# Keys-values product in the middle of a step, the state brought up to date one step later, two row buffers

### What does this kernel compute?

```python
h = _layernorm(x) * (1 + ca) + sa
vp = _ln(h, in_ln_w, in_ln_b) @ W_in                 # 128 -> 512
v, p = jnp.split(vp, 2, axis=-1)
q = softmax(to_heads(_ln(h, q_ln_w, q_ln_b) @ Wq + bq))
k = softmax(to_heads(_ln(h, k_ln_w, k_ln_b) @ Wk + bk))
k = (1 - smear) * k + smear * k_prev                 # k_prev: the position before
q, k = q / s, k / s
attn = tril(einsum('bhid,bhjd->bhij', q, k) * mask)  # mask: exp(-slope * distance) in 8 heads, 1 in 8
norm = 1 / (attn.sum(-1) + eps)
o = einsum('bhij,bhjd->bhid', attn * norm, v)
x = x + ga * _ln(silu(p) * o @ W_out)
h = _layernorm(x) * (1 + cb) + sb
top_logits, top_idx = top_k(h @ Wg.T, 2)             # 2 of 8 experts for each row
top_w = softmax(top_logits)
x = x + gb * sum over the two of top_w * (gelu(h @ W1[e].T + b1[e]) @ W2[e].T + b2[e])
```

### Which lines change?

- TensorE forms the keys-values product after the values products 0 and 2 of the same step, and before 1 and 3, instead of at the end of the step.
- VectorE makes the masked copy `own_kv` right after the query weights `qw`, ahead of the routing work and of the next keys `kf`. The decay and sum of `state` are done one step later, after the fourth masked block of scores, in `carry`.
- In the last chunk (the last 4 steps) the weighted keys, the product, its copy and the state are left out; no later chunk reads them.
- The buffers of routed rows and destinations, of which one was kept for the last chunk and the other served all the rest, alternate by chunk, each with its own semaphore.

The diff, without the list of semaphore names:

```diff
@@ -322,13 +322,13 @@
 
             return not isinstance(c, int) or c >= BEHIND
 
-        def last_chunk(g):
-
-            return int(isinstance(g, int) and g == NC - 1)
-
         def z_there(n):
 
             return not isinstance(n, int) or 4 * AHEAD <= n + 6 < NT
+
+        def carried(n):
+
+            return min(n, NT - B)
 
         heads = lambda ap: ap.rearrange("p (h f) -> p h f", f=DH)
 
@@ -395,7 +395,8 @@
 
             first_rows = [row_of(t) for t in range(4)]
             sp.wait_ge(s["padd"], 16 * (E + 1))
-            sp.wait_ge(s["c_sc"], 16 * 2 * NT)
+            for i in range(2):
+                sp.wait_ge(s[f"c_sc{i}"], 16 * NT)
             for u in range(RING):
                 fetch(u, u, 0, first_rows[u] if u < 4 else None)
             with sp.Fori(1, TURNS) as k:
@@ -448,7 +449,8 @@
                 until(act, s["sum"], n)
                 act.activation(ex[:, :], qk[:, :], ACT.Exp).then_inc(s["e"], 1)
                 until(act, s["pvp"], n + 1)
-                until(act, s["u"], n - 1)
+                until(act, s["u"], carried(n - 1))
+                until(act, s["o"], n - 1)
                 act.copy(vs[:, b % 2, :, 0:DH], heads(PV[:, 0:DE])).then_inc(s["vv"], 1)
                 until(act, s["sp"], n - 3)
                 act.copy(ps_[:, b, :], PV[:, DE:]).then_inc(s["vp"], 1)
@@ -483,10 +485,9 @@
 
             def rows_of(g):
 
-                if not last_chunk(g):
-                    until(act, s["c_sc"], 128 * g)
+                until(act, s[f"c_sc{g % 2}"], 128 * (g // 2))
                 until(act, s["n_af"], 4 * g + 7)
-                act.copy(rows_at[last_chunk(g)][:, :, :, 0:D],
+                act.copy(rows_at[g % 2][:, :, :, 0:D],
                          h_chunk(g).unsqueeze(2).to_broadcast([P, B, 2, D])).then_inc(s["c_r"], 1)
 
             def weigh(g):
@@ -643,12 +644,12 @@
 
             def send(g, i):
 
-                at, choice, b = last_chunk(g), i // B, i % B
+                at, choice, b = g % 2, i // B, i % B
                 if i == 0:
                     until(pool, s["c_di"], g + 1)
                 pool.indirect_dma_start(
                     X, bass.IndirectOffsetOnAxis(ap=desti[:, at, choice, b:b + 1], axis=0),
-                    rows_at[at][:, b, choice, :], None).then_inc(s["c_sc"], 16)
+                    rows_at[at][:, b, choice, :], None).then_inc(s[f"c_sc{g % 2}"], 16)
 
 
             SENDS = {(3, 0): (0,), (3, 1): (1, 2, 3), (0, 0): (4,), (0, 1): (5, 6, 7)}
@@ -667,10 +668,11 @@
 
             def step(c, b, first=False, last=False):
                 n = c * 4 + b
-                until(pool, s["kf"], n + 1)
-                until(pool, s["u"], n)
-                pool.tensor_tensor(heads(kw[:, :]), heads(kf[:, b % 2, 0:P]), bcast(cst[:, C_WK:C_WK + HD], DH),
-                                   ALU.mult).then_inc(s["kw"], 1)
+                if c < NC - 1:
+                    until(pool, s["kf"], n + 1)
+                    until(pool, s["u"], n)
+                    pool.tensor_tensor(heads(kw[:, :]), heads(kf[:, b % 2, 0:P]), bcast(cst[:, C_WK:C_WK + HD], DH),
+                                       ALU.mult).then_inc(s["kw"], 1)
                 sends(c, b, 0)
                 if not first:
                     gate(n - 1, (b - 1) % B)
@@ -845,7 +847,8 @@
                 until(dve, s["kb"], n * 16 - 48)
                 if isinstance(n, int) and n == 0:
                     dve.wait_ge(s["half_ok"], 2)
-                until(dve, s["u"], n - 1)
+                until(dve, s["u"], carried(n - 1))
+                until(dve, s["tk"], n - 1)
                 dve.tensor_tensor(kf[:, b % 2, :], k1[:, :], kp[:, b, :], ALU.add).then_inc(s["kf"], 1)
 
             def back(n, b):
@@ -872,6 +875,21 @@
                 mask = cst[:, C_MASK + 4 * j * P:C_MASK + 4 * (j + 1) * P].rearrange("p (h i) -> p h i", i=P)
                 dve.tensor_tensor(Pm[:, 4 * j:4 * j + 4, :], S[j % 2][:, :].rearrange("p (h i) -> p h i", i=P), mask,
                                   ALU.mult).then_inc(s["pm"], 1)
+
+            def carry(n, b):
+                until(dve, s["s1"], n + 1)
+                until(dve, s["o"], n + 1)
+                for half_ in range(2):
+                    own = state[:, b, 8 * half_:8 * half_ + 8, 0:VW]
+                    dve.scalar_tensor_tensor(own, own, cst[:, C_LAM + half_:C_LAM + half_ + 1],
+                                             own_kv[:, 8 * half_:8 * half_ + 8, :], ALU.mult, ALU.add).then_inc(s["st"], 1)
+
+            def products(n):
+                until(dve, s["u"], n + 1)
+                until(dve, s["st"], 2 * n)
+                dve.tensor_tensor(own_kv[:, :, :], M[:, 0:2 * HV].rearrange("p (h w) -> p h w", w=VW),
+                                  cst[:, C_BM:C_BM + 2 * HV].rearrange("p (h w) -> p h w", w=VW),
+                                  ALU.mult).then_inc(s["s1"], 1)
 
             def step(c, b, first=False, last=False):
                 n = c * 4 + b
@@ -888,8 +906,12 @@
                     front2(n + 1, nxt)
                 masked(n, 2)
                 masked(n, 3)
+                if 0 < n <= NT - B:
+                    carry(n - 1, (b - 1) % B)
                 if not last:
                     queries(n + 1, nxt)
+                if c < NC - 1:
+                    products(n)
                 if b == 1 and routed(c):
                     choose(c - BEHIND)
                 if b == 2 and routed(c):
@@ -897,17 +919,6 @@
                 if not last:
                     front3(n + 1, nxt)
                 statistics(n)
-
-                until(dve, s["u"], n + 1)
-                dve.tensor_tensor(own_kv[:, :, :], M[:, 0:2 * HV].rearrange("p (h w) -> p h w", w=VW),
-                                  cst[:, C_BM:C_BM + 2 * HV].rearrange("p (h w) -> p h w", w=VW),
-                                  ALU.mult).then_inc(s["s1"], 1)
-                until(dve, s["s1"], n + 1)
-                until(dve, s["o"], n + 1)
-                for half_ in range(2):
-                    own = state[:, b, 8 * half_:8 * half_ + 8, 0:VW]
-                    dve.scalar_tensor_tensor(own, own, cst[:, C_LAM + half_:C_LAM + half_ + 1],
-                                             own_kv[:, 8 * half_:8 * half_ + 8, :], ALU.mult, ALU.add).then_inc(s["st"], 1)
                 if b == 0 and routed(c):
                     take_logits(c - BEHIND)
 
@@ -990,14 +1001,13 @@
 
             def settle(g):
 
-                rows = rows_at[last_chunk(g)]
+                rows = rows_at[g % 2]
 
                 until(dve, s["c_e2"], g + 1)
                 dve.tensor_scalar_add(e3[:, :], e2[:, :], 1.0).then_inc(s["c_w"], 1)
                 dve.tensor_tensor(posr[:, :, :], posb[:, :, :],
                                   cst[:, C_REG:C_REG + E].unsqueeze(1).to_broadcast([P, B, E]), ALU.add).then_inc(s["c_pl"], 1)
-                if not last_chunk(g):
-                    until(dve, s["c_sc"], 128 * g)
+                until(dve, s[f"c_sc{g % 2}"], 128 * (g // 2))
                 until(dve, s["c_w"], 3 * g + 1)
                 dve.reciprocal(rows[:, :, 0, D], e3[:, :]).then_inc(s["c_w"], 1)
                 dve.tensor_copy(rows[:, :, :, D + 1].bitcast(I32), ids[:, :, :]).then_inc(s["c_id"], 1)
@@ -1014,7 +1024,7 @@
                 until(dve, s["c_pl"], 5 * g + 5)
                 until(dve, s["c_w"], 3 * g + 3)
                 until(dve, s["c_r"], g + 1)
-                dve.tensor_copy(desti[:, last_chunk(g), :, :], dest[:, :, :]).then_inc(s["c_di"], 1)
+                dve.tensor_copy(desti[:, g % 2, :, :], dest[:, :, :]).then_inc(s["c_di"], 1)
 
             dve.wait_ge(s["g1"], 2)
             front1(0, 0)
@@ -1233,8 +1243,8 @@
                 half_ = j // 2
                 lhsT = state[:, b, 4 * j:4 * j + 4, :].rearrange("p h w -> p (h w)")
                 oj = O[:, j * P:(j + 1) * P]
-                carried = qT[:, b % 2, P:] if half_ else qw[:, b % 2, :]
-                pe.matmul(oj, lhsT, carried, start=True, stop=False, skip_group_check=True)
+                rhs = qT[:, b % 2, P:] if half_ else qw[:, b % 2, :]
+                pe.matmul(oj, lhsT, rhs, start=True, stop=False, skip_group_check=True)
                 for i in range(4):
                     h = 4 * j + i
                     ins = pe.matmul(oj[32 * i:32 * i + VW, :], vs[:, b % 2, h, :], Pm[:, slot(h), :],
@@ -1244,7 +1254,7 @@
 
             def g_back(n):
                 until(pe, s["oc"], n + 1)
-                until(pe, s["s1"], n + 1)
+                until(pe, s["s1"], carried(n + 1))
                 until(pe, s["av"], n)
                 for j in range(4):
                     ins = pe.transpose(M[:, j * P:(j + 1) * P], oT[:, j, :], ident)
@@ -1268,6 +1278,14 @@
                 for i in range(2):
                     ins = pe.matmul(TA[:, 256:256 + D], gT[:, i, :], wo_sb[:, i, :], start=i == 0, stop=i == 1)
                 ins.then_inc(s["y"], 1)
+
+            def products(n, b):
```

(18 more changed lines are left out.)

### What does the profiler show before the change?

One profiled execution on the slowest core, in us unless ns is written; L12 is line 12 of the kernel. 1 busy time (PEld: TensorE's weight loads), 2 busy tenths in 40 slices (PEclk: granted clock), 3 DMA queues, 4 the chain that ended last, 5 costly groups with the idle time before them and its releaser, 6 DMA issues.

```text
span 659.9 us, 15388 instructions
## 1 busy us (share of the span) xinstructions
PE 518.1 (79%) x3971; PEld 364.2 (55%) x3972; DVE 469.4 (71%) x1609; ACT 296.0 (45%) x843; POOL 379.7 (58%) x558
## 2 busy tenths in 40 slices
PE   4485969899889889889879989871259999999900
PEld 3142535455456446446546546441159999999900
DVE  7748758787977976976987977824526666666638
ACT  1142436465555555464456454412126565655600
POOL 1212336565686586586587585566715666666645
PEclk9596979999998998997998998965559999999965
DMA  9000160000010010000000010000222222222166
GB/s 302 15 9 8 40 265 15 12 9 18 14 33 22 9 33 27 10 30 22 17 30 27 13 34 25 13 27 10 70 58 68 61 65 68 68 59 68 55 186 197
DMA packets 40732, 34.81 MB, mean 53 GB/s; under 512 B 6381, under 2 KB 37584, under 8 KB 40288
## 3 DMA queue, kind: packets, MB, share of 16 engines
q1 hardware_dynamic: 31696, 23.10, 12.3%
q0 software_dynamic: 4320, 8.47, 3.7%
q10 hardware_dynamic: 4656, 2.53, 1.3%
HBM read 18.72 MB, written 11.61 MB: 46 GB/s over the span
## 4 chain that ended last, share of the span: by engine, by line
POOL 30%; issue 26%; DVE 23%; PE 15%; DMA 3%; ACT 1%; SPq 1%; POOLq 1%; DVEq 0%; ACTq 0%
POOL expert_out L713 10%; POOL expert_in L649 6%; PE S L1221 3%; POOL nrs L610 3%; DVE Pm L873 3%; PE O L1237 2%; DVE nst L950 2%; PE O L1240 2%; POOL seen_p L712 2%; DMA kp<-k 2%; DVE qw L867 2%; POOL gg L666 2%; POOL np L625 1%; POOL y_all L638 1%; POOL k L598 1%
## 5 line engine op out<-in xcount | busy, mean ns | idle before, releaser
L564 ACT ACTIVATE Pm<-S,smallt 128x128 f32<-128x128 f32 x284 | 81.0, 368 | 77.1 <-PE S L1366 77.1
L713 POOL DMA_INDIRECT expert_out<-kp,state x71 | 72.9, 1026 | 36.2 <-issue 36.2
L873 DVE TENSOR_TENSOR Pm<-S,cst 128x512 f32<-128x512 f32 x128 | 82.2, 683 | 13.0 <-PE S L1221 11.0
L1221 PE MATMUL S<-qeo,kT 32*128 32x256 f32 x512 | 78.5, 424 | 0.0
L1366 PE MATMUL S<-zT_all 128*128 128x128 f32 x568 | 77.3, 280 | 0.0
L1366 PEld LDWEIGHTS S<-zT_all 128*128 128x128 f32 x568 | 70.7, 196 | 0.5
L610 POOL TENSOR_TENSOR nrs<-nve,half 128x4 f32<-128x4 f32 (+3 forms) x35 | 31.9, 910 | 61.5 <-DVE nve L957 61.2
L649 POOL DMA_INDIRECT expert_in<-work,desti x56 | 56.0, 1001 | 14.6 <-issue 13.6
L1105 DVE COPY zT_all<-w1T 128x512 f32 x71 | 30.4, 428 | 41.0 <-PE S L1366 26.3
L1240 PE MATMUL O<-Pm,vs 128*17 128x128 f32 x1024 | 57.4, 299 | 0.0
L1221 PEld LDWEIGHTS S<-qeo,kT 32*128 32x128 f32 x512 | 48.1, 196 | 14.9 <-issue 7.4
(11 more groups left out here) (224 smaller groups left out, 1216.7 us busy)
## 6 DMA issues: line engine op xcount, KB each, us to landing
state<-expert_in SPq DMA_DIRECT2D x71, 65.0 KB
kp<-k SPq DMA_DIRECT2D x32, 112.0 KB, 2.1
x_all<-in_x_dram SPq DMA_DIRECT2D x8, 256.0 KB, 6.5
w1T<-in_W1T_dram SPq DMA_DIRECT2D x1, 2048.0 KB, 8.8
w2T<-in_W2T_dram SPq DMA_DIRECT2D x1, 2048.0 KB, 14.1
y_all<-expert_out SPq DMA_DIRECT2D x8, 256.0 KB, 4.9
w1T<-expert_out SPq DMA_DIRECT2D x8, 256.0 KB, 5.4
out_dram<-x_all ACTq DMA_DIRECT2D x8, 256.0 KB, 2.6
```

The lines of the kernel that those rows point to most:

```text
L564: act.activation(hT[:, u % 2, k, :], S[u % 2][:, k * P:(k + 1) * P], ACT.Gelu, bias=smallt[:, bass.ds(e * 4 + k + SM_B1, 1)]).then_inc(s[" ...
L713: pool.indirect_dma_start(Y, bass.IndirectOffsetOnAxis(ap=xt[:, u, D + 1:D + 2].bitcast(I32), axis=0), ys[:, u, :], None, bounds_check=2 * ...
L873: dve.tensor_tensor(Pm[:, 4 * j:4 * j + 4, :], S[j % 2][:, :].rearrange("p (h i) -> p h i", i=P), mask, ALU.mult).then_inc(s["pm"], 1)
L1221: ins = pe.matmul(S[j % 2][:, half_ * 256:(half_ + 1) * 256], kT[r:r + 32, half_, :], qeo[r:r + 32, b % 2, half_, :, :], start=True, stop= ...
```

### How fast was the old version?

| | before |
|---|---|
| median of 3 runs (lowest to highest) | 659.53 us (655.45 to 659.94) |
| the profiled execution's own time | 661.79 us |
| its span in the profile | 659.9 us |
| mean granted TensorE clock (share of full) | 0.878 |
| PE (TensorE matmul) busy | 518.1 us, 79% |
| DVE (VectorE) busy | 469.4 us, 71% |
| POOL (GpSimd) busy | 379.7 us, 58% |
| ACT (ScalarE) busy | 296.0 us, 45% |

### What did the forecast say?

A loop from VectorE's keys through GpSimd, ScalarE and TensorE was taken as the bound. 4 us saved and 4 us lost cancel; the last chunk's 4 us and tail's 1 us leave 659.5 - 5 = 654.5 us, range 646 to 663.

### Faster or slower?

New time over old: 1.0077, so slower.

The changed kernel takes 661.88 us (median of 20 runs, 659.34 to 669.39), the kernel before 656.99 us in the same comparison (20 runs, 652.32 to 661.30). The ratio is 1.0077, 95% interval 1.0050 to 1.0103: the change costs about 5 us. The runs of the kernel before spread over 9 us, and the execution of it that was profiled (661.79 us) lies 4.8 us over its median, while the profiled one of the changed kernel (660.89 us) lies 1.0 us under its own. So the two spans, 659.9 and 659.1 us, must not be subtracted; the steps inside them can be compared.

A forecast was written before the change was run, and what follows sets the result against it.

The forecast's parts named there:

- The step that failed: At b = 1 and 2, without a VectorE gap, keys come perhaps 0.4 us later: 10 steps, 4 us back.
- strongest counter-case: b = 1 and 2 pay 1.5 us in 10 steps, less 5 us: 669 us; slower by over 1% had chance 0.15.
- The state's length: VectorE's state update, taken as 0.63 us, part of the 1.06 us put ahead of the keys.
- The idle 1.30 us at b = 3: VectorE's gap before the keys, also in unrouted chunks, can hold the moved work; about 0.3 us saved, some 15 steps: 4 us.
- The last chunk: Work disappears in its four steps: 1 us a step, 4 us, and 1 us for the tail.
- the tail: Last step: a copy behind TensorE's product, ahead of the final division, disappears; 1 us.
- The row buffers: The second buffer of routed rows was put at next to nothing.

### Why was the prediction wrong?

**The outcome.** 654.5 us was forecast, a gain of 5 us from 659.5 us. In the comparison the kernel before took 656.99 us and the changed one 661.88 us, 0.77% slower (ratio 1.0077). The main cause is the place of the state's update, ahead of the next keys. With that update alone put back behind the keys, everything else as changed, the kernel took 656.95 us, ratio 0.9981 (0.9952 to 1.0010): 6.3 us less by the ratios, 4.9 us by the medians, which is the whole loss. The profiles say where: in the ten routed steps at b = 1 and 2 the changed kernel needs 7.1 us more than the kernel before (120.06 against 112.98 us), and with the state put back 0.7 us more (113.69 us).

**The step that failed.** The prediction saw that 1.06 us of copy and state move ahead of the keys, and that VectorE has no gap there at b = 1 and 2. It priced this at 0.4 us a step, 4 us in all, in both kinds of step, and gave no ground for taking less than the 1.06 us. Measured it is 0.7 us a step on the mean, and the two kinds differ.

At b = 1 it is 1.2 us, 10.67 to 11.87 us: more than the full 1.06 us, with nothing given back. Such a step begins when TensorE is through with the long one at b = 0; its keys have then been ready for 3.2 us and more (chunks 3 to 5, both kernels), so earlier keys there gain nothing. It ends with VectorE's keys. From its key transposes to the end of the masks it takes 7.27 us in both kernels, and from there to the next keys 4.12 us in place of 2.92.

At b = 2 the saving does come back. From keys to exponential it is 4.86 us in both kernels, as the exponential stands behind ScalarE's normalisation and that behind GpSimd's power; but TensorE's transposes no longer wait for the copy, and the masks are done 0.5 us sooner after the key transposes (8.1 in place of 8.6 us). That pays for the 0.2 to 0.5 us that the keys come later behind them. At full clock these steps last what they did (11.66 and 11.90 us against 12.03 and 11.89). The price there was one that the prediction did not have: TensorE waits 1.87 us for the keys in place of 0.5 us, and after two of four such waits its clock fell, to 0.74 and 0.87 on the mean of the step, for 13.33 and 12.77 us in place of 11.89.

The prediction's strongest counter-case, the full price of 1.06 us and more at b = 1 and 2 with nothing given back (669 us), was the right mechanism at b = 1, at 1.2 in place of 1.5 us a step, and the wrong one at b = 2.

**Copy and state are not alike.** The masked copy ahead of the keys costs 0.55 us in a step at b = 1 (11.22 against 10.67 us), but is paid back at b = 2, so that the ten steps grow by 0.7 us only. The state on top of it costs 0.64 us more at b = 1 (11.87 us) and 0.2 us at b = 2 at full clock; half of its 6.4 us in the ten steps comes from b = 2, nearly all in the two steps with the lowered clock. One profile of each kernel is there, and the mean granted clock of the changed kernel's 20 runs lay anywhere from 0.859 to 0.877, so this half is the uncertain one. Moved alone in the kernel before, the state cost only 0.2% (658.29 us, interval -0.1% to +0.5%), although the ten steps grew by 3.6 us, as the steps of chunk 1 and the one behind them gained 2.4 us. So it is shown that the state ahead of the keys costs the changed kernel its loss, and not shown that it would cost as much in any other order.

**The state's length.** The prediction took 0.63 us for the two operations from a place where they run undisturbed. In the new place they run beside two wide operations of GpSimd and take up to 1.76 us. With GpSimd held back until the state was done they took 0.62 us again, but GpSimd's operations then stretched the next operations, and the way from masks to keys shortened by only 0.29 of 4.11 us. In the kernel before, the query weights and a small subtraction had met the same two. The disturbance stays with the place, whoever stands there. How the cost at b = 1 divides between the 0.63 us of work and the overlap stays open: holding GpSimd back cost more by itself (679.59 us) than it could tell.

**The idle 1.30 us at b = 3.** The prediction let this gap hold the moved work and counted 0.3 us saved a step over 15 steps, 4 us. It did hold the copy and the state: the keys came without idle time. The saving was mis-sized: chunk 1 gained 1.4 us and the steps at b = 3 gained 0.9 us, 2.3 us together in one pair of profiles. From keys to keys the step at b = 3 stayed at 10.8 us, and behind these keys the next exponential waits for GpSimd, which issues three scattered rows before the power (240.55 us in the kernel before, with the keys at 236.70).

**The last chunk.** Leaving out the work that nobody reads was right in kind, sized at 5 us, measured at 3.3 us (654.47 us with this omission alone, ratio 0.9950). The 1 us that the 5 us held for the tail came to 0.24 us in the profiles. **The row buffers** are worth nothing measurable, as forecast (ratio 0.9953 with the omission and the buffers).

**A term that was missing.** TensorE's product in the middle of the step had no term in the sum. The kernel with it in the middle, copy and state behind the keys, took 659.44 us against 656.08 us with it at the end: 0.52% by the ratios, barely clear of chance. In a step at b = 0 the product in the middle falls into a stretch of half speed and costs 1.07 us in place of 0.55.

**The sum.** By differences of ratios, times 657 us: omission and buffers -3.1, product to the middle +3.4, copy ahead of the keys -1.6, state ahead of the keys +6.3; together +5.0 us. That they add up to the measured change proves nothing, since each is the difference of two neighbours in a row of ratios that ends at the changed kernel's. The second is hardly larger than its uncertainty of about 2.7 us and the third is smaller; the last is clear.

### What carries over to other kernels?

In a loop of steps over several engines, find the one operation that starts the next turn (here the keys) and price whatever is put ahead of it at its full length; set time saved behind it against that only where the chain from it really runs through the place that got shorter (here at b = 2, and not at b = 1, which begins when TensorE is free). Work that moves everywhere should be priced by kind of step. Ask what another engine's longer wait does to it: here TensorE's clock fell after some of the waits. When an operation is moved, take its length from what the neighbouring engine does at the new place, and ask also which operation it shelters there.

### What did the runs show of the hardware?

Operations of VectorE with both inputs in SBUF are stretched by GpSimd's wide elementwise operations: the state's pair from 0.63 to 1.75 us beside a 128x256 and a 128x384 one, the query weights from 0.28 to 0.71 us. The masked copy, which reads PSUM and one SBUF tile, took 0.43 to 0.44 us in all 32 steps of the kernel before, and 0.44 us as well with the state put back, where it ran inside GpSimd's 128x384 sum (261.24 us, the sum from 260.76 to 261.83 us). The Trainium skill, page "SBUF — State Buffer", section "Who interferes with whom", says that a VectorE instruction with two SBUF inputs contends with a GpSimd instruction that reads SBUF, for ports that only one of them can hold, and that a VectorE instruction with at most one SBUF input does not contend; the trace agrees on both for these operations. It does not agree for every pair: in the kernel before, the state's pair stood wholly inside the recorded time of GpSimd's small power (`nrs`, 1.01 us for 128x4) in 14 of 32 steps, and took 0.63 us every time. Recorded times of GpSimd are rough, so that the two did read at the same moment is not shown.

TensorE waited 1.87 to 1.88 us for the keys before each of the first four steps at b = 2 of the changed kernel. After the wait that ended at 215.80 us the granted clock was 0.50 up to 218.60 us, the lower of its two levels (half speed), and the next projection took 2.06 us; after the one that ended at 267.65 us it stayed at full, and the projection took 1.10 us. The mean clock of the four steps was 0.74, 0.87, 1.00 and 1.00. In the kernel before, with waits of 0.47 to 0.59 us, it was 1.00 in all four. Over whole executions the mean granted clock was 0.888 in the kernel before (35 runs), 0.886 to 0.889 in the three kernels with copy and state behind the keys (12 runs each), 0.879 with the state ahead of the keys and the copy behind them, 0.876 the other way round (12 runs each), and 0.872 in the changed kernel (20 runs, on another occasion). So late keys are paid for twice in some steps. In the profiled pair the two steps with the lowered clock hold 2.3 of the 7.1 us; their share in the medians was not measured.
